# Head 5 of the last two chunks computed densely, and dense marks ahead of index rows there

**Trace summary.** The page is one execution under the profiler, slowest core; times in us unless marked ns, Lnnn a source line. Parts: engine busy times, 40 slices in busy tenths (PEclk is TensorE's granted clock), DMA queues, the critical chain, the costliest instruction groups (busy, mean ns, idle before and its releaser), DMA issues.

```text
span 5168.0 us, 63280 instructions
## 1 busy us (share of the span) xinstructions
PE 3458.3 (67%) x14840; PEld 2081.0 (40%) x14840; DVE 3716.8 (72%) x12857; ACT 2926.6 (57%) x7662; POOL 3709.9 (72%) x3654
## 2 busy tenths in 40 slices
PE   4234455568768857777778857777778746667767
PEld 2122223344445534444445434445444423334445
DVE  5698769987797698877788598877888867633322
ACT  4367536675574566575575476675585434444443
POOL 0277777777767677777777777777777777777774
PEclk6556565568869868879879968879879757668655
DMA  4255434442333353352343353352342222222221
GB/s 122 66 131 132 101 81 127 112 127 73 97 103 76 85 133 96 89 132 75 86 124 77 96 137 96 89 137 72 90 119 65 68 58 66 64 61 70 58 53 29
DMA packets 219524, 474.43 MB, mean 92 GB/s; under 512 B 76996, under 2 KB 89988, under 8 KB 218116
## 3 DMA queue, kind: packets, MB, share of 16 engines
q0 software_dynamic: 116736, 239.31, 18.1%
q1 hardware_dynamic: 102422, 231.08, 16.5%
HBM read 450.06 MB, written 20.05 MB: 91 GB/s over the span
## 4 chain that ended last, share of the span: by engine, by line
POOL 35%; DVE 20%; issue 18%; PE 16%; ACT 8%; DMA 1%; SPq 0%; DVEq 0%; POOLq 0%; ACTq 0%
POOL rows L707 35%; ACT rows L858 4%; PE small L1671 3%; PE acc L1567 2%; DVE wide L1084 2%; PE wide L1639 2%; PE s_bank L1579 2%; DVE e_ring L1131 1%; PE wide L1517 1%; DVE hot_f L1296 1%; PE wide L1502 1%; DVE wide L1066 1%; PE small L1655 1%; PE wide L1648 1%; DVE arena L1094 1%
## 5 line engine op out<-in xcount | busy, mean ns | idle before, releaser
L707 POOL DMA_INDIRECT rows<-in_tables,row_i x3648 | 3709.4, 1017 | 1396.7 <-issue 1395.2
L858 ACT ACTIVATE rows<-rows,weight 128x128 f32<-128x128 f32 x3648 | 1088.4, 389 | 286.4 <-DMA rows<-in_tables,row_i 286.2
L1579 PE MATMUL s_bank<-turned_parts,select 128*128 128x384 bf16 x1920 | 497.4, 375 | 261.1 <-ACT e_ring L802 260.1
L1567 PE MATMUL acc<-e_ring,t_ring 128*128 128x384 f32 x1280 | 631.3, 579 | 12.4 <-issue 8.5
L1639 PE MATMUL wide<-k_t,q_t 64*128 64x512 f32 (+3 forms) x960 | 495.7, 638 | 80.2 <-issue 61.0
L1671 PE MATMUL small<-rows,ident 128*128 128x128 f32 x2688 | 469.3, 347 | 103.9 <-DVE rows L1390 103.5
L1648 PE MATMUL wide<-ident,prob 128*128 128x128 f32 x1440 | 279.6, 339 | 350.9 <-ACT prob L844 350.4
L1671 PEld LDWEIGHTS small<-rows,ident 128*128 128x128 f32 x2688 | 451.0, 261 | 136.5 <-issue 135.2
L1131 DVE SCALAR_TENSOR_TENSOR e_ring<-m_bank,e_ring 128x384 f32<-128x384 f32 x640 | 353.0, 552 | 209.8 <-ACT e_ring L802 109.8
L1590 PE MATMUL m_bank<-turned_parts,select 128*128 128x384 bf16 x640 | 235.7, 368 | 368.4 <-DVE e_ring L1131 367.5
L1655 PEld LDWEIGHTS small<-k_and_v,prob_t 128*128 128x128 f32 x2880 | 431.5, 228 | 80.5 <-issue 52.9
(11 more groups left out here) (187 smaller groups left out, 5769.8 us busy)
## 6 DMA issues: line engine op xcount, KB each, us to landing
arena<-bc_rows SPq DMA_DIRECT2D x192, 384.0 KB
c_ring<-bc_rows SPq DMA_DIRECT2D x192, 384.0 KB
rows<-in_tables,row_i POOLq DMA_INDIRECT x3648
t_ring<-in_dense_tables SPq DMA_DIRECT2D x160, 256.0 KB
bc_rows<-bc_f SPq DMA_DIRECT2D x48, 384.0 KB
arena<-in_x SPq DMA_DIRECT2D x11, 1024.0 KB, 9.5
arena<-in_x SPq DMA_DIRECT2D x3, 896.0 KB, 12.7
out<-out_s SPq DMA_DIRECT2D x36, 32.0 KB
```

The source lines that it names most:

```text
L707: nc.gpsimd.indirect_dma_start(rows[:, i % SLOTS, j, :], None, tables, bass.IndirectOffsetOnAxis(ap=row_i[:, g % AHEAD, at:at + 1], axis=0 ...
L858: last = nc.scalar.mul(rows[:, at, j, :], rows[:, at, j, :], weight[:, g % AHEAD, h, j:j + 1])
L1567: nc.tensor.matmul(acc[:, 0:CH], t_ring[:, part % TABLE_SLOTS, done % TABLE_PART, :], e_ring[:, done % E_SLOTS, :], start=(c == 0), stop=( ...
L1579: mm = nc.tensor.matmul(s_bank[:, 0:CH], select[:, c, :], turned_parts[:, n % 2, d, i, :], start=(i == 0), stop=(i == 2))
```

**Starting point.**

- median of 3 runs: 5163.61 us (5158.28 to 5165.23)
- the profiled execution: 5169.87 us, span 5168.0 us
- granted TensorE clock, mean: 0.74
- PE busy: 3458.3 us (67%)
- DVE busy: 3716.8 us (72%)
- ACT busy: 2926.6 us (57%)
- POOL busy: 3709.9 us (72%), 3648 indirect DMAs

**Computes.**

```python
# per token and head (8 heads), tables of 4096 rows per head, 64 wide
q = (x @ Wq_pk) ...
sim = einsum('pbnhd,pkhd->pbnhk', q, pk_keys)          # 2 sides x 64 keys
scores, idx = top_k(sim, 16)                           # on each side
score = scores[0][..., :, None] + scores[1][..., None, :]
final_scores, pk_idx = top_k(score, 16)                # 16 of 256 pairs
final_scores = softmax(final_scores)
k = einsum('bnhk,bnhkd->bnhd', kv_scores, keys_table[ind])
v = einsum('bnhk,bnhkd->bnhd', kv_scores, values_table[ind])
out = causal_softmax(q k^T) v                          # 1152 tokens per sequence
return out.reshape(...) @ Wo
```

**Patch.** In chunks 10 and 11 (tiles 30 to 35) head 5 is a dense head too, with ring places of the ended scan as its memory. In those tiles the ranking makes the dense marks ahead of the index rows (`COMPARE`, `ADD_UP`), the first of them not until the scan has ended, and the dense ticks may start 13 steps ahead instead of 10. Loops that ran over heads (3, 7) run over `dense_heads(n)`.

```diff
-DENSE_LEAD, DENSE_LEAST = 10, 4
+DENSE_LEAD, DENSE_LEAST, THIRD_LEAD = 10, 4, 13
-DENSE_HEADS = (3, 7)
+DENSE_HEADS = (3, 7, 5)
+THIRD_FROM = 10
+def dense_heads(n):
+    return () if n < DENSE_FROM else (3, 7) if n < THIRD_FROM else (3, 5, 7)
+def third_tile(g):
+    return g // 3 >= THIRD_FROM
 def dense_head(g, h):
-    return dense_tile(g) and h in DENSE_HEADS
+    return h in dense_heads(g // 3)
...
-    dense = [(COUNTS, 0), (PARTS, 0)] + [(what, d) for d in range(2) for what in (MARK, RANKS)]
+    dense = [(COUNTS, 0), (PARTS, 0)] + [(what, d) for d in range(len(dense_heads(g // 3)))
+                                        for what in (MARK, RANKS)]
+    if third_tile(g):
+        return halves + pairs + dense + rows + [(SOFTMAX, 0)]
     return halves + pairs + rows + (dense if dense_tile(g) else []) + [(SOFTMAX, 0)]
...
-            if prepared >= 3 * n + 3 and steps <= DENSE_LEAD:
+            if prepared >= 3 * n + 3 and steps <= (THIRD_LEAD if n >= THIRD_FROM else DENSE_LEAD):
                 quota = min(left, max(-(-left // max(1, steps)), DENSE_LEAST))
...
-        late = ranks and step > 4 * ranks[0][0] - RANK_LEAD + 4
+        late = ranks and (step > 4 * ranks[0][0] - RANK_LEAD + 4 or not ticks and third_tile(ranks[0][0]))
...
-            if piece[0] >= COMPARE and step < 4 * (t - AHEAD) + 4:
+            if piece[0] in ((COMPARE, ADD_UP, SOFTMAX) if third_tile(t) else range(COMPARE, SOFTMAX + 1)) and (
+                    step < 4 * (t - AHEAD) + 4):
                 break
+            if piece[0] == COUNTS and third_tile(t) and (ticks or j < len(SCAN)):
+                break
...
+        apart_3 = sb("apart_3", [P, 1, 2, KEYS])
+        c_flat = c_ring[:].rearrange("p a b c -> p (a b c)")
+        ... flags_3, taken_3, depth_3, top_of_3, natural_3 lie in c_flat
+        third_turned = [arena[:, 2 * i * CH:2 * (i + 1) * CH].bitcast(BF16).rearrange("p (a t) -> p a t", a=4)
+                        for i in range(2)]
+        third_acc = ring(5, 2)
...
             def prepare(g):                                  # ScalarE
                 if n >= DENSE_FROM + 2:
-                    act.wait_ge(summed, 2 * KEY_CHUNKS * (n - DENSE_FROM - 1))
+                    act.wait_ge(summed, KEY_CHUNKS * UNIT_AT[n - 1, 3])
+                if third_tile(g):
+                    nc.scalar.copy(turned_of(n, 5)[:, :, lo:lo + P], wide[:, 2, :].rearrange("p (a t) -> p a t", t=P))
...
             def prepare(g):                                  # TensorE
-                for i in range(8):
+                for i in range(4 * len(dense_heads(g // 3))):
```

More of the change, by code:

```diff
@@ L101, in row_groups @@
     if dense_tile(g):
-        cuts = (-1, *DENSE_HEADS, HEADS)
+        cuts = (-1, *dense_heads(g // 3), HEADS)
         return [heads for heads in (tuple(range(a + 1, b)) for a, b in zip(cuts, cuts[1:])) if heads]
@@ L123 @@
 GROUP_AT = {key: i for i, key in enumerate((g, h[0]) for g in range(ALL_TILES) for h in row_groups(g))}
-DENSE_UNITS = [(n, d) for n in range(DENSE_FROM, ALL_CHUNKS) for d in range(len(DENSE_HEADS))]
+DENSE_UNITS = [(n, h) for n in range(ALL_CHUNKS) for h in dense_heads(n)]
+UNIT_AT = {key: i for i, key in enumerate(DENSE_UNITS)}
 DENSE_TICKS = len(DENSE_UNITS) * KEY_CHUNKS
+THIRD_TICK = UNIT_AT[THIRD_FROM, 3] * KEY_CHUNKS
 DENSE_LAG = 3
-DENSE = []
-for _k in range(DENSE_TICKS):
-    DENSE += [_k] + [None] * DENSE_LAG * ((_k + 1) % (len(DENSE_HEADS) * KEY_CHUNKS) == 0)
+DENSE, DENSE_ENDS = [], {}
+for _n in range(DENSE_FROM, ALL_CHUNKS):
+    for _h in dense_heads(_n):
+        DENSE += range(UNIT_AT[_n, _h] * KEY_CHUNKS, (UNIT_AT[_n, _h] + 1) * KEY_CHUNKS)
+    DENSE += [None] * DENSE_LAG
+    DENSE_ENDS[_n] = len(DENSE)
 SCAN = []
@@ L192, in make_plan @@
         if k < len(DENSE):
-            units = len(DENSE_HEADS) * KEY_CHUNKS + DENSE_LAG
-            n = DENSE_FROM + k // units
-            left = units - k % units
+            n = next(n for n in range(DENSE_FROM, ALL_CHUNKS) if k < DENSE_ENDS[n])
+            left = DENSE_ENDS[n] - k
             steps = 12 * n + 3 - step
-            if prepared >= 3 * n + 3 and steps <= DENSE_LEAD:
+            if prepared >= 3 * n + 3 and steps <= (THIRD_LEAD if n >= THIRD_FROM else DENSE_LEAD):
                 quota = min(left, max(-(-left // max(1, steps)), DENSE_LEAST))
@@ L215, in make_plan @@
                 break
+            if piece[0] == COUNTS and third_tile(t) and (ticks or j < len(SCAN)):
+                break
             pieces.append(ranks.pop(0))
-        unprepared = [t for t, piece in pieces if piece == (RANKS, 1)]
+        unprepared = [t for t, piece in pieces if piece == (RANKS, len(dense_heads(t // 3)) - 1)]
         if s == 0 and g:
@@ L461, in program, with turned_of, acc_of, marked @@
         acc_t = sb("acc_t", [P, 2, 2, CH])
+        apart_3 = sb("apart_3", [P, 1, 2, KEYS])
+        c_flat = c_ring[:].rearrange("p a b c -> p (a b c)")
+        flags_3 = c_flat[:, 0:CANDS].rearrange("p (d c) -> p d c", d=1)
+        taken_3 = c_flat[:, 64:64 + TOP].rearrange("p (d j) -> p d j", d=1)
+        depth_3 = c_flat[:, 128:128 + 2 * TOP].bitcast(U16).rearrange("p (d s j e) -> p d s j e", d=1, s=2, e=2)
+        top_of_3 = c_flat[:, 192:192 + 2 * TOP].bitcast(U16).rearrange("p (d s j e) -> p d s j e", d=1, s=2, e=2)
+        natural_3 = c_flat[:, 256:256 + 4 * KEYS].bitcast(BF16).rearrange("p (d a s k) -> p d a s k", d=1, a=4, s=2)
+        third_turned = [arena[:, 2 * i * CH:2 * (i + 1) * CH].bitcast(BF16).rearrange("p (a t) -> p a t", a=4)
+                        for i in range(2)]
+        third_acc = ring(5, 2)
+        def turned_of(n, h):
+            return turned_parts[:, n % 2, h // 4, :, :] if h != 5 else third_turned[n % 2]
+        def acc_of(n, h):
+            return acc_t[:, n % 2, h // 4, :] if h != 5 else third_acc[n % 2]
+        def marked(d):
+            return (depth[:, d, :, :, :], top_of[:, d, :, :, :], natural[:, d, :, :, :]) if d < 2 else (
+                depth_3[:, 0, :, :, :], top_of_3[:, 0, :, :, :], natural_3[:, 0, :, :, :])
+        dense_sets = ((slice(3, 8, 4), (3, 7), apart, flags, taken, depth, top_of, natural),
+                      (slice(5, 6), (5,), apart_3, flags_3, taken_3, depth_3, top_of_3, natural_3))
+        def sets_of(g):
+            return dense_sets if third_tile(g) else dense_sets[:1]
         rows_flat = rows[:].rearrange("p h j r -> p (h j r)")
@@ L651, in dense_tick @@
                     sync.dma_start(t_ring[:, part % TABLE_SLOTS, :, :],
-                                   dense_tables[DENSE_UNITS[unit][1], :, q * TABLE_PART:(q + 1) * TABLE_PART, :]
+                                   dense_tables[DENSE_HEADS.index(DENSE_UNITS[unit][1]), :, q * TABLE_PART:(q + 1) * TABLE_PART, :]
                                    ).then_inc(table_in[part % TABLE_SLOTS], 16)
@@ L788, in acc_copy @@
                 if k is not None and k % KEY_CHUNKS == KEY_CHUNKS - 1:
-                    n, d = DENSE_UNITS[k // KEY_CHUNKS]
+                    n, h = DENSE_UNITS[k // KEY_CHUNKS]
                     act.wait_ge(summed, k + 1)
[L791 to L794, removed]
+                    if n >= DENSE_FROM + 2 and h != 5:
+                        act.wait_ge(small_use.filled, small_use.after(("kv", 3 * (n - 2) + 2, h)))
+                    nc.scalar.copy(acc_of(n, h), acc[:, 0:CH]).then_inc(acc_copied, 1)
             def dense_tick(x):
@@ L1176, in _ @@
             groups = range(2 * HEADS)
-            dense_two = slice(DENSE_HEADS[0], DENSE_HEADS[-1] + 1, DENSE_HEADS[-1] - DENSE_HEADS[0])
             def half_of(k):
@@ L1192, in find_a @@
                 if dense_tile(g) and k == 0:
[L1193 to L1198, removed]
+                    for which, heads, rest, *_ in sets_of(g):
+                        last = nc.vector.tensor_tensor(
+                            rest[:].rearrange("p d s k -> p s d k"),
+                            sims[:].rearrange("p (s h) k -> p s h k", s=2)[:, :, which, :],
+                            top_v[:].rearrange("p (s h) j -> p s h j", s=2)[:, :, which, 0:1]
+                            .broadcast_to([P, 2, len(heads), KEYS]), ALU.subtract)
+                    yield from after(last)
                 for q in half_of(k):
@@ L1264, in shift @@
                 if dense_tile(g):
-                    for h in DENSE_HEADS:
+                    for h in dense_heads(g // 3):
                         last = nc.vector.match_replace(cand[:, h, :], best[:, h, 8:16], cand[:, h, :], LOWEST)
@@ L1305, in counts @@
             def counts(g, k):
[L1307 to L1320, removed]
+                for which, _, _, free, *_ in sets_of(g):
+                    last = nc.vector.tensor_scalar(free[:], cand[:, which, :], LOWEST, None, ALU.is_equal)
@@ new lines, in counts @@
+                yield from after(last)
+                for _, _, _, free, used, *_ in sets_of(g):
+                    for a in range(5):
+                        m, o = LIMITS[a], PLACES[a]
```

(57 more changed lines are left out.)

**Forecast.** It took GpSimd's gathers as the limit before, and TensorE's busy time plus stalls as what keeps the dense steps from the full gain: 5163.6 - 25 - 25 = 5113 us, 5065 to 5165 in 8 of 10 cases.

**Effect.** Change in run time: -1.5%.

The changed kernel takes 5084.18 us (median of 4 runs, 5079.07 to 5090.1), against 5164.42 us before in runs beside it: a ratio of 0.9847, with a 95% interval of 0.9832 to 0.9863. That is 80 us less, 71 to 87 by the interval. The profiled execution has a span of 5077.3 us, 90.7 us under that of before; 6.0 of those are already there ahead of step 104, where the two kernels do nearly the same.

A forecast was written before the change was run, and what follows sets the result against it.

The forecast's parts named there:

- the gathers set the pace: Last fifth: GpSimd's gathers, 1.26 us each, set the pace; if they stayed the limit, 96 fewer would save 121 us.
- the 16 steps of tiles 30 to 33: Dense steps from tile 30 on: each falls only from 30.3 to about 28.7 us, saving 25 us.
- the price of one tick: Dense steps from tile 30: about one tick more each, 2.75 us of TensorE, raising its busy time from 22.4 to 25.1 us.
- that rise: Dense steps: a TensorE clock rising above 0.80 would give some time back; no size given.
- the last eight steps: Steps behind the last dense tick: 27 us each for 30.3, with TensorE needing 20.5 us at clock 0.52; saves 25 us.
- the ticks of chunk 10 before tile 30: Before tile 30: chunk 10's dense ticks fit in what the gathers leave; no term in the sum.
- the 62 us behind the last gather: The end of the kernel, behind the last gather: its 62 us stay unchanged.
- The strongest way to the other side: 64 ticks cost 253 us in full against 189 us of row waits, ending near 5200 us; chance of slower 0.13.

**Why the prediction was right, and where its steps missed.**

The forecast was 5113 us, 5065 to 5165, with 0.77 on faster by over 0.2%. The kernel took 5084.18 us, 80 us faster: direction and range held, the size was 30 us short.

The main cause is the pace of the gathers. Before, GpSimd issued one indirect DMA after the other up to 60.8 us before the end, 1.25 us each in the last fifth (0.94 busy, 0.30 gap), and ScalarE was on their heels. With 96 gathers fewer the last one ends 125.6 us sooner in the profiled executions: 4.9 of these lie ahead of the first gather of tile 26, and 120.7 behind it, for 96 x 1.25 = 120. In all seven kernels with these 96 gathers fewer, the gathers from tile 26 to the last take 1094.6 to 1105.8 us, for 1222.7 before. With head 5 left out altogether and nothing added, the kernel became 103 us faster (92 to 114). The Trainium skill says in "Perfetto Trace Analysis", What "DMA-bound" means, that an issuing engine whose track is solid with DMA slices is bound by descriptor generation and not by data movement. The trace agrees as far as it goes: nothing but gaps of 0.30 us stands between the slices of 0.94, and the DMA engines are busy only 18 to 25%.

The lag below is the time from the end of a head's last gather to ScalarE's first multiplication of its rows.

- That the gathers set the pace, 121 us if nothing else did: right.
- That the 16 steps of tiles 30 to 33 would fall from 30.3 to only about 28.7 us, for 25 us: wrong, and the largest miss. They fell from 30.0 to 24.6 us, for 87 us, some 7 of which make up for lag of the steps before. The step added the price of one tick, 2.75 us, to TensorE's 22.4 busy us and read the 25.1 us as a wall. The plan in fact lays 2.4 ticks more into each of these steps on average, since the two steps without ticks between the chunks are gone too, and still TensorE's busy time is 20.4 us a step for 20.0 before, 83% of it for 67%. Each tick became cheaper: two matmuls of 518 ns, three of 334 to 350 and one of 338, 2.4 us for 2.75, as the granted clock rose from 0.77 to 0.92 between 4560 and 4832 us (0.50 is 1.2 GHz, 1.00 is 2.4). TensorE's stalls on ScalarE and VectorE shrank too, from 1.2 to 0.5 us a tick. Other matmuls of a step became shorter with the clock: the 512-column scores took 720 ns for 784, the transposes of the probabilities 288 for 350. The forecast named that rise and left it out of the sum. The Trainium skill writes in "Perfetto Trace Analysis", Matmul Optimizations, that "the matmul engine dynamically scales power based on utilization". The dense stretches agree, with 0.77 at 72% busy and 0.92 at 83%; the last tiles do not, with 0.51 at 78% busy, and there the measurement decides.
- That the last eight steps would take 27 us for 30.3, 25 us (26 by its own numbers): about right, 26.1 for 30.4, 34 us. The forecast's own reading, 20.5 us of TensorE busy 71% at best, would have given 28.8 us; TensorE was busy 20.4 us a step, at 78%.
- That the ticks of chunk 10 before tile 30 would fit in what the gathers leave: wrong. The 16 steps before tile 30 took 36.8 us more. It was not a cost at once, as the gathers ran on in their slots; it made ScalarE late by 42.5 us at tile 30, and part of that stayed. About half of it came from the ranking, which the forecast gave no term: with head 5's ticks left out, these 16 steps still took 17.5 us more, with a lag of 44.0 us at tile 28 and 25.2 at tile 30.
- That the 62 us behind the last gather would stay: wrong. They became 95.7 us, with the lag at the last gather at 32.0 us for 1.7.

That the range held is in part luck: by steps, the forecast was 62 us short in tiles 30 to 33 and 9 in the last two, and 37 too good before tile 30, and these offset each other.

What came back of the 120 us is the lag at the last gather, and it has two parts. The first, 11 to 16 us, is made in the last two steps. The clock is 0.51 there, attention reaches over 9 key tiles, and a step takes about 27 us, while each of these two steps is left with one gathered head, 20.0 us of gathers. With head 5 left out and nothing added, the lag grew from 1.7 us at head 2 of the last tile to 15.6 at its last head; in the changed kernel from 16.5 to 32.0. With the ranking slowed, cutting the attention of the last two tiles to 6 key tiles took the lag at the last gather from 12.7 to 1.7 us.

The second, about 15 us, is carried from before tile 30: 125 pieces of ranking lie in steps 104 to 116 instead of 91, and between 4100 and 4500 us TensorE waits for VectorE's masks 110.9 us for 50.1. With 106 pieces in those steps, by the rate alone put back (which also moves some ticks), the lag at the last gather was 12.7 us for 32.0 and the span 19.9 us shorter. With the order alone put back, 114 pieces and the same ticks, it was 16.2 us. The extra ticks do not make that part but keep it from melting: with the ranking as changed and head 5's ticks left out, the same 44 us of lag at tile 28 had gone by tile 33, while with them 27 to 42 us were left there.

The strongest way to the other side, 64 ticks paid in full with 3.95 us each for 5200 us, failed at its price: the steps that hold 8 or 9 ticks ran at 24.6 us.

What stays open: whether the rate put back alone is faster in timed runs than the change (0.982 against 0.9847, with intervals that overlap), whether order and rate act by anything but the amount of ranking that they lay into steps 104 to 116, since a kernel that holds the amount and changes only the order was not tried, and whether another head than 5, which would leave more gathers to the last two steps, would end sooner.

**What to carry to other kernels.**

Where one engine issues at its own pace through a ring, price a change as the end of its last issue plus the lag of the consumers there, not step by step: work can be paid in the slack of the ring and be free, or be carried as lag to the end. A lag is harmless while later steps are shorter than the pace, and lasts where they are as long; so put extra work early only if it does not fill the steps that would catch up. Look at the last few steps by themselves: an average of 25 us of gathers a step hid that the last two had 20 and took 27. A busy share of TensorE at a granted clock below 1 need not be a wall, since the clock may rise with more work, as it did here in the dense ticks and not behind them.

**What the runs showed of the hardware.**

The granted clock rose with TensorE's load in stretches with dense ticks, 0.69 at 56% busy, 0.77 at 72% and 0.92 at 83%, but it was 0.51 at 78% busy in the last tiles, which have none. A busy share alone therefore does not tell the clock.

The indirect DMAs kept a gap of 0.30 us to the next everywhere in the last fifth, but not their length. The gathers of before from 4560 to 4832 us, where no ranking is left, and from 4100 to 4500 us, beside the ranking (ns min/median/max):

```profile
L707 POOL DMA_INDIRECT rows<-in_tables,row_i x219: 940/944/956, 4559.4 to 4831.6; - x110
```

```profile
L707 POOL DMA_INDIRECT rows<-in_tables,row_i x311: 940/944/1985, 4099.7 to 4499.5; - x156
```

In the second stretch 26 of 310 gathers took over 1.1 us, and 24 of the 26 ran beside one of VectorE's ranking operations on `hot_f`. Their mean was 0.98 us there and 0.94 in the first. TensorE's and ScalarE's load did not show: from 4560 to 4832 us the gathers took 0.94 us in both kernels, with TensorE busy 72% and 83%. The busier ranking of the change did not add to it either: POOL's busy time in 4100 to 4500 us is 305.53 us before and 305.52 after.
